# A tile's input turned on TensorE, and a second list spread over nine blocks: one edit to a windowed state-space and expert kernel

## The chip, the cores and the metric

The kernel runs on one core of a Trainium2 chip. The metric is the device time of one execution in microseconds (us). The kernel before takes 1864.97 us, the median of 3 runs (1864.04 to 1866.19).

## The reference

The input `x` is 16 x 56 x 56 tokens of 96 channels. Two layers follow each other, both with a residual. Cut to what matters:

```
n  = layernorm(x)                                    # per token, no weights
w  = layernorm(windows_7x7(n)) * ln1_w + ln1_b       # 49 tokens of a window in order
h_t = w_t @ Bm + h_(t-1) @ A                         # a scan over the 49 tokens
xr = unwindow(h @ Cm)
x  = x + xr + gelu(layernorm(xr)*ln2_w+ln2_b @ W1 + b1) @ W2 + b2
t  = layernorm(x)
p  = softmax(t @ gate_w + gate_b);  keep the two best of 4 experts, renormalise
out = x + sum over the two experts e of p_e * (gelu(t @ w1[e] + b1[e]) @ w2[e] + b2[e])
```

All is float32; the two layer norms in a row are folded into one scaling, and the weights and biases of the norms into the matrices at the start of the kernel.

## The kernel before, in words

**Tiles.** A tile is one position of the 7 x 7 window, over all 1024 windows: 49 tiles of 1024 tokens, in the order of the scan. Tokens lie on 128 partitions in 8 groups (`SUBS`), channels are 96. The program is written out engine by engine (SyncE, GpSimd, ScalarE, VectorE, TensorE). Each engine's instructions run in the order in which the program lists them, and each waits for counts of semaphores; nothing is planned or reordered by a compiler.

**Stage one** loops over periods p from -3 to 48. In one period the tile p+3 has its statistics taken (`in_stats`, `variance`, on VectorE), and GpSimd raises the variance to the power -1/2 (`rstd_of_x_and_t`). Tile p+2 is scaled (`scale_x`). Tile r = p+1 takes the step of the scan: `from_state(r)` is the product of the state before, `from_input(r)` that of the input, both into `mix_ps`; ScalarE copies the state to `h_t`; `sum_xr(r)` multiplies it by Cm (`c_aug`); VectorE takes the statistics of that product, `shift_of_r`, ScalarE normalises it (`normalise_xr`), and TensorE turns it to channels (`to_channels`, L1151). Tile p runs its MLP (`up`, `gelu`, `down`), tiles behind it their gate scores (`gate`), their place in the sorted list (`positions`), and GpSimd scatters their rows to HBM (`scatter`).

**How the input gets onto channels.** The statistics come from `x_in` (tokens on partitions, `load_x`, a ring of 5). The product needs channels on partitions: the host also delivers each tile that way (`x_raw_t`, `load_x_t`, a ring of 2). The scale of a token is then needed along the free axis on all 96 partitions. So `turn_rstd(t)` on SP waits for `rstd_xt`, saves its 1024 values to HBM (L334), waits for the landing, and reads them back broadcast to 96 partitions (L338) into `rstd_t`; `scale_x(t)` on VectorE (L848) multiplies into `x_t`.

**The start.** VectorE prepares the weights of the MLP (`first_weights`: sums and casts of high and low parts, up to `prep` 8) and the input matrix (`centred_weights`: the mean taken out of `b_aug`, `gate_sums` 2). TensorE's `gate_products` multiply matrices by the gate's weights (`gate_sums` 3), `gate_columns` (L770 to L773, VectorE) copies them into `c_aug`, `b2_col` and `d_mlp` (`gate_sums` 4). The first product of tile 0 waits for all four counts, for `x_t`, and for three rows of biases that SP copies (`bias_rows` 48: L359 into `b_aug`, L362 and L363 into `w_hi`). ScalarE issues the loads of the weights first, and `load_experts` (576 KB twice) in period -2. SP's own order at the start is: `load_x` and `load_x_t` of tiles 0 and 1, `turn_rstd(0)`, the three bias rows, `load_x` of tiles 2 to 4, `turn_rstd(1)`, five spare blocks (L370), then for each t from 2 on `load_x_t(t)`, `load_x(t+3)`, `turn_rstd(t)`.

**Stage two** loops over 103 blocks of 512 tokens sorted by their pair of experts. In a block six units run `up2`, `gelu2`, a split into high and low parts, and `down2`. TensorE turns the next block's rows once a block (`turn_t`, L1221) and the results (`turn_y2`); VectorE combines, GpSimd writes the rows out. For each block b SP issues, in this order, two up weights (L428) and two down weights (L434) into a ring of 4, and then the rows of block b+2 (`load_rows`, L416), for which it first waits until `combined` frees a buffer. Which rows and experts a block takes is read from a list (`table`): the first 48 blocks' list is made before stage one ends, the second when all tokens have been placed, in blocks 10 and 11. At block 14 (`SECOND_AT`) SP writes six pads behind the last rows of each pair (`write_pads`, L398), saves the list to HBM (L384, L385), waits for the landing (L386), reads it back (L387, L389) and waits again, all before the rows of block 16.

Of the kernel before, what the change touches and what calls it, by code (L numbers as in the profile page):

```python
# [9 lines left out]
ALU = mybir.AluOpType  # L10
# [100 lines left out]
def build_program(nc, x, x_chan, up_w, state_w, turned_w, mlp_down_w, down_w, gate_w, up_b, gate_b, down_b, ln_wb, out):  # L111
# [19 lines left out]
    with ctx:  # L131
# [122 lines left out]
        prep, act_prep, later_prep, later_rows = sem("prep"), sem("act_prep"), sem("later_prep"), sem("later_rows")  # L254
        bias_sums, bias_rows, gate_sums = sem("bias_sums"), sem("bias_rows"), sem("gate_sums")
        expert_saved, mlp_loaded = sem("expert_saved"), sem("mlp_loaded")

# [61 lines left out]
        def _(sp):  # L319
# [6 lines left out]
            def load_x_t(t):  # L326
                if t >= XT_RING:
                    sp.wait_ge(x_t_ok, t - XT_RING + 1)
                sp.dma_start(x_raw_t[:, t % XT_RING, :], x_chan[t, :, :]).then_inc(x_t_loaded[t % XT_RING], 16)

            def turn_rstd(t):

                sp.wait_ge(rstd_xt_ok, t + 1)
                sp.dma_start(rstd_rows[t, :].rearrange("(p s) -> p s", s=SUBS), rstd_xt[:, t % 2, 0, :]).then_inc(rstd_saved, 16)  # L334
                if t >= 1:
                    sp.wait_ge(x_t_ok, t)
                sp.wait_ge(rstd_saved, 16 * (t + 1))
                sp.dma_start(rstd_t[:, :], rstd_rows[t:t + 1, :].to_broadcast([C, TOK])).then_inc(rstd_t_loaded, 16)  # L338
# [14 lines left out]

            for t in range(XT_RING):
                load_x(t)
                load_x_t(t)
            turn_rstd(0)
            sp.wait_ge(prep, 3)
            sp.dma_start(b_aug[C:C + 1, 0:C], b_row[:, COL_B:COL_W1]).then_inc(bias_rows, 16)  # L359
            sp.wait_ge(zeroed, 2)  # L360
# [3 lines left out]
            for t in range(XT_RING, X_RING):  # L364
                load_x(t)
            turn_rstd(1)
            sp.wait_ge(const_step, CONSTS)
# [12 lines left out]
            def send_list(run):  # L380

                blocks = slice(0, SOON) if run == 0 else slice(SOON, BLOCKS)
                sp.wait_ge(list_step, run * (LIST_STEPS + TAKEN_STEPS) + LIST_STEPS)
                sp.dma_start(block_list[blocks, :], blk_i[blocks, :]).then_inc(list_saved, 16)  # L384
                sp.dma_start(pair_list[blocks, :], pair_1h[blocks, :, :].rearrange("p a e -> p (a e)")).then_inc(list_saved, 16)  # L385
                sp.wait_ge(list_saved, 32 * (run + 1))  # L386
                sp.dma_start(table[0:1, 3 * blocks.start:3 * blocks.stop],  # L387
                             block_list[blocks, :].rearrange("(o b) i -> o (b i)", o=1)).then_inc(list_loaded, 16)
                sp.dma_start(pair_of[:, blocks, :, :].rearrange("p b a e -> p (b a e)"),  # L389
                             pair_list[blocks, :].rearrange("(o b) i -> o (b i)", o=1).to_broadcast(  # L390
                                 [P, (blocks.stop - blocks.start) * 2 * EXPERTS])).then_inc(pairs_loaded, 16)
                sp.wait_ge(list_loaded, 16 * (run + 1))

            def write_pads():
                sp.wait_ge(pads_placed, 1)
                for k in range(TYPES):
                    at = sp.value_load(pad_at[0:1, k:k + 1], min_val=0, max_val=SPARE - BLK)
                    sp.dma_start(sorted_rows[bass.ds(at, BLK), :].rearrange("(p s) c -> p (s c)", s=BSUBS),  # L398
                                 pad_rows[:, :, :].rearrange("p s c -> p (s c)")).then_inc(padded, 16)

# [5 lines left out]

            send_list(0)
            sp.wait_ge(expert_saved, 16 * 5 * EXPERTS)
            for i in range(ROW_RING):
# [33 lines left out]
            for b in range(1, BLOCKS):  # L443
                for q in (2 * b, 2 * b + 1):
                    load_up(q)
                    load_down(q)
                if b == SECOND_AT:
                    write_pads()
                    send_list(1)
                if b + 2 == SOON:  # L450
                    all_rows_there()
                if b + 2 < BLOCKS:
                    load_rows(b + 2)
# [4 lines left out]
        def _(pool):  # L458
# [41 lines left out]
            def rstd_of_x_and_t(t):  # L500
# [4 lines left out]
                if tile(t - 4):  # L505
                    pool.wait_ge(var_ok[LN_T], t - 3)
                if 2 <= t < TILES + 2:
                    pool.wait_ge(rstd_saved, 16 * (t - 1))
                if tile(t - 6):
# [69 lines left out]
        def _(act):  # L579
# [12 lines left out]

            act.activation(y_sb[0:C, 0, 0:EXPERTS], a_aug[:, C:CG], ACT.Gelu)

            def load_experts():
# [53 lines left out]
            for p in periods():  # L649
# [29 lines left out]
                if tile(p):  # L679
                    copy_y(p, 1)  # L680
                if p == -2:
                    load_experts()
# [48 lines left out]
        def _(dve):  # L731
# [11 lines left out]

            def first_weights():
                dve.wait_ge(ones_set, 4)
                dve.wait_ge(prep, 2)
                dve.wait_ge(bias_sums, 1)
                dve.tensor_copy(b_row[:, COL_B:COL_W1], turn_ps[0:1, 0:C]).then_inc(prep, 1)
                dve.tensor_tensor(b_row[:, COL_W1:COL_E], turn_ps[0:1, BANK:BANK + HID], b_row[:, COL_W1:COL_E],
                                  ALU.add).then_inc(prep, 1)  # L750
# [16 lines left out]
            def gate_columns():  # L767
                dve.wait_ge(gate_sums, 3)
                dve.wait_ge(mlp_loaded, 16 * MLP_LOADS)
                dve.tensor_copy(c_aug[C:CG, CG:CGX], ident[C:CG, C:CG])  # L770
                dve.tensor_copy(c_aug[0:C, C:CG], mix_ps[0:C, BANK:BANK + EXPERTS])
                dve.tensor_copy(b2_col[C:CG, 0:1], mix_ps[C:CG, BANK + (1 + KB) * EXPERTS:BANK + (1 + KB) * EXPERTS + 1])
                dve.tensor_copy(d_mlp[:, :, C:CG], mix_ps[:, BANK + EXPERTS:BANK + (1 + KB) * EXPERTS].rearrange(  # L773
                    "p (k e) -> p k e", k=KB)).then_inc(gate_sums, 1)
# [67 lines left out]
            def scale_x(t):  # L842
                i = t % XT_RING
                dve.wait_ge(x_t_loaded[i], 16 * (t // XT_RING + 1))
                dve.wait_ge(rstd_t_loaded, 16 * (t + 1))
                if t >= 1:
# [129 lines left out]
            for p in periods():  # L976
# [14 lines left out]
                if p == -3:  # L991
                    scaled_weights()
                    first_weights()
                if p == -2:
                    gate_columns()
                    rank_weights()
                if tile(p - 2):
# [10 lines left out]
                if p == KNOWN + 3:  # L1008
                    list_blocks(0, 1)
                if tile(p + 2):  # L1010
                    scale_x(p + 2)
# [10 lines left out]
                if p == -3:  # L1022
                    centred_weights()
                if p == -1:
# [99 lines left out]
        def _(pe):  # L1124
# [6 lines left out]
                      start=True, stop=True).then_inc(bias_sums, 1)  # L1131
            pe.wait_ge(const_step, CONSTS)
            pe.wait_ge(gate_loaded, 16 * GATE_LOADS)
            pe.matmul(mix_ps[0:C, 0:EXPERTS], ones[0:C, 0:C], gate_raw[:, :], start=True, stop=True)
# [3 lines left out]
            def gate_products():  # L1138
                pe.wait_ge(gate_sums, 2)
                pe.wait_ge(mlp_loaded, 16 * MLP_LOADS)  # L1140
                gw = b_aug[0:C, C:CG]
                at = lambda n: slice(BANK + n * EXPERTS, BANK + (n + 1) * EXPERTS)
                pe.matmul(mix_ps[0:C, at(0)], turned[:, 0:C], gw, start=True, stop=True)
                for k in range(KB):
                    pe.matmul(mix_ps[:, at(1 + k)], turned[:, C + k * P:C + (k + 1) * P], gw, start=True, stop=True)
                pe.matmul(mix_ps[0:CG, BANK + (1 + KB) * EXPERTS:BANK + (1 + KB) * EXPERTS + 1], b_aug[0:C, :], b2_col[0:C, 0:1],
                          start=True, stop=True).then_inc(gate_sums, 1)
# [6 lines left out]
            def up(t, u):  # L1154
# [3 lines left out]
                if n == 0:  # L1158
                    pe.wait_ge(prep, 8)
                    pe.wait_ge(zeroed, 3)  # L1160
                if n >= 2:
                    pe.wait_ge(gelu_done, n - 1)
# [21 lines left out]
            def from_state(r):  # L1184
                if r == 0:
                    pe.wait_ge(gate_sums, GATE_SUMS)
                if r >= 1:
# [6 lines left out]
            def from_input(r):  # L1194
                pe.wait_ge(x_t_ok, r + 1)
                if r == 0:
                    pe.wait_ge(bias_rows, 48)
                for h in range(2):
                    ins = pe.matmul(mix_ps[0:CG, half(h)], b_aug[:, :], x_t[:, half(h)], start=(r == 0), stop=True)  # L1199
                ins.then_inc(h_summed, 1)  # L1200

            def sum_xr(r):
                pe.wait_ge(h_t_ok, r + 1)
                for s in range(SUBS):
# [28 lines left out]
            for p in periods():  # L1233
# [5 lines left out]
                if tile(r):  # L1239
                    from_input(r)  # L1240
                if tile(p):
                    up(p, 0)
# [12 lines left out]
                if tile(p):  # L1255
# [3 lines left out]
                    down(p, 3)  # L1259
                if p == -2:  # L1260
                    gate_products()
                if tile(p):
# [111 lines left out]
```

## Time and profile before

| | |
|---|---|
| median of 3 runs | 1864.97 us (1864.04 to 1866.19) |
| the profiled execution | 1863.09 us, span 1861.4 us |
| TensorE (PE) busy | 1809.9 us, 97% |
| VectorE (DVE) busy | 1527.7 us, 82% |
| ScalarE (ACT) busy | 1489.4 us, 80% |
| GpSimd (POOL) busy | 1432.4 us, 77% |
| mean DMA rate | 168 GB/s |

The profile is of one execution; its times count from the start of the span. The profiled execution took 1.7 us more than its span. A busy share is a mean over the whole run; the stages differ. Matmuls are pipelined, their ends are modelled, so TensorE's busy time is not time at its peak. `PEld` is the loading of TensorE's weights; `SPq` and `ACTq` are DMAs that SyncE and ScalarE issue, with the time of the issue and not of the transfer. In square brackets stands how long the engine was idle before an instruction, and what ended that.

### The profile page before, as it was taken

The numbers are of one execution on the slowest core, as the hardware profiler recorded it, in microseconds if no ns is written. First come the engines' busy times: TensorE is split into PE (matmuls) and PEld (weight loads), VectorE is DVE, ScalarE is ACT, GpSimd is POOL, SyncE is SP. The second block draws the span as 40 slices with busy tenths as digits, with TensorE's granted clock in tenths as the row PEclk, the third lists the DMA queues.
The fourth block names the chain that finished last, engine by engine and source line by source line (L and its number), as shares of the span: only waits on it lengthen the run. The fifth ranks groups of instructions, "written<-read, shape, count | busy, mean of one in ns | idle before, by whom it ended". The sixth has DMA issues, their size and how long they took to land.

```text
span 1861.4 us, 35592 instructions
## 1 busy us (share of the span) xinstructions
PE 1809.9 (97%) x8486; PEld 1258.2 (68%) x8486; DVE 1527.7 (82%) x6498; ACT 1489.4 (80%) x2823; POOL 1432.4 (77%) x1097
## 2 busy tenths in 40 slices
PE   5999999999999999999998999999999999999997
PEld 3566665666656666556776777777777777777775
DVE  6899999999999999987886777777777777777775
ACT  1677777777777777778997999999999999999996
POOL 3388888888888888876886878887777777777776
PEclk9999999999999999999998999999999999999999
DMA  6253443344443334335667766666666666666662
GB/s 192 84 166 121 129 125 122 110 122 126 125 125 113 121 121 127 108 124 156 203 208 233 218 214 210 212 213 204 210 210 209 209 205 205 205 205 212 214 209 82
DMA packets 139737, 312.03 MB, mean 168 GB/s; under 512 B 35066, under 2 KB 43925, under 8 KB 139530
## 3 DMA queue, kind: packets, MB, share of 16 engines
q1 hardware_dynamic: 104424, 249.10, 44.5%
q0 software_dynamic: 32000, 58.87, 9.0%
q10 hardware_dynamic: 3106, 1.78, 0.5%
q8 instruction: 70, 1.15, 0.3%
q14 instruction: 137, 1.12, 0.2%
HBM read 243.43 MB, written 67.19 MB: 167 GB/s over the span
## 4 chain that ended last, share of the span: by engine, by line
PE 53%; POOL 23%; issue 13%; DVE 7%; ACT 0%; DVEq 0%; POOLq 0%; ACTq 0%
POOL sorted_rows L522 12%; PE mix_ps L1298 8%; PE mix_ps L1300 8%; PE mix_ps L1299 8%; POOL rstd_xt L511 6%; PE turn_ps L1284 4%; PE up_ps L1284 4%; POOL rstd_r L498 4%; PE turn_ps L1285 4%; PE up_ps L1285 4%; PE turn_ps L1286 4%; PE up_ps L1286 4%; PE tok_ps L1309 4%; PE y_ps L1221 2%; DVE rows L857 1%
## 5 line engine op out<-in xcount | busy, mean ns | idle before, releaser
L570 POOL DMA_INDIRECT out<-out_sb,idx x412 | 430.3, 1045 | 240.8 <-DVE out_sb L1077 127.3
L1036 DVE TENSOR_TENSOR g_lo<-g,g_hi 128x512 fp32r<-128x512 f32 x618 | 423.9, 687 | 194.8 <-ACT g_hi L698 194.4
L522 POOL DMA_INDIRECT sorted_rows<-rows,pos x392 | 452.3, 1154 | 116.7 <-issue 102.4
L698 ACT CAST g_hi<-g 128x512 fp32r<-128x512 f32 x618 | 381.5, 617 | 13.1
L546 POOL TENSOR_TENSOR ex<-euler,rows 128x16 f32<-128x16 f32 x103 | 306.3, 2974 | 0.4
L1173 PE MATMUL y_ps<-g,d_mlp 128*100 128x512 f32 x588 | 292.7, 592 | 0.2 <-ACT g L630 0.2
L1298 PE MATMUL mix_ps<-g_hi,ew 128*96 128x512 f32 x618 | 244.7, 396 | 0.2 <-DVE g_lo L1036 0.2
L1300 PE MATMUL mix_ps<-g_lo,ew 128*96 128x512 f32 x618 | 244.5, 396 | 0.0
L1299 PE MATMUL mix_ps<-g_hi,ew 128*96 128x512 f32 x618 | 243.6, 394 | 0.0
L630 ACT ACTIVATE g<-up_ps 128x512 f32<-128x512 f32 x294 | 170.7, 597 | 64.6 <-PE up_ps L1166 54.6
L692 ACT ACTIVATE g<-up_ps 128x512 f32<-128x512 f32 x308 | 183.7, 597 | 39.8 <-PE up_ps L1286 26.9
L692 ACT ACTIVATE g<-turn_ps 128x512 f32<-128x512 f32 x310 | 184.5, 595 | 30.3 <-PE turn_ps L1286 20.6
L1164 PE MATMUL up_ps<-y_hi,w_hi 98*128 98x512 f32 x294 | 193.4, 658 | 2.7 <-DVE y_lo L980 2.6
L511 POOL TENSOR_TENSOR rstd_xt<-var_eps,neg_half 128x16 f32<-128x16 f32 (+1 forms) x53 | 145.7, 2749 | 46.7 <-DVE var_eps L811 45.7
L660 ACT COPY h_t<-mix_ps 100x1024 f32<-100x1024 f32 x49 | 49.6, 1012 | 149.0 <-PE mix_ps L1199 149.0
L706 ACT ACTIVATE y_sb<-mix_ps,ew 96x512 f32<-96x512 f32 x206 | 140.9, 684 | 21.5 <-PE mix_ps L1300 1.9
L620 ACT ACTIVATE rows<-rows,shift_t,rstd_xt 128x96 f32<-128x96 f32 x392 | 145.9, 456 | 0.0
L1284 PE MATMUL up_ps<-y_hi,ew 98*128 98x512 f32 x308 | 135.5, 440 | 7.8 <-issue 7.8
L612 ACT ACTIVATE xr_n<-mix_ps,shift_r,rstd_r 128x96 f32<-128x96 f32 x392 | 131.5, 441 | 11.0 <-DVE shift_r L830 10.7
L1284 PE MATMUL turn_ps<-y_hi,ew 98*128 98x512 f32 x310 | 136.3, 440 | 1.0 <-DVE y_lo L974 1.0
L1299 PEld LDWEIGHTS mix_ps<-g_hi,ew 128*96 128x96 f32 x618 | 101.1, 164 | 43.8
L1300 PEld LDWEIGHTS mix_ps<-g_lo,ew 128*96 128x96 f32 x618 | 99.7, 161 | 43.4
(185 smaller groups left out, 3964.5 us busy)
## 6 DMA issues: line engine op xcount, KB each, us to landing
ew<-expert_w SPq DMA_DIRECT2D x206, 384.0 KB, 4.1
ew<-expert_w SPq DMA_DIRECT2D x206, 288.5 KB, 3.6
rows<-sorted_rows SPq DMA_DIRECT2D x103, 394.0 KB
x_in<-in_x SPq DMA_DIRECT2D x49, 384.0 KB, 3.1
x_raw_t<-in_x_chan SPq DMA_DIRECT2D x49, 384.0 KB, 4.9
rstd_t<-rstd_rows SPq DMA_DIRECT2D x49, 384.0 KB, 4.0
out<-out_sb,idx POOLq DMA_INDIRECT x412
sorted_rows<-rows,pos POOLq DMA_INDIRECT x392
```

The lines of the kernel that those rows point to most:

```text
L511: pool.tensor_tensor(rstd_xt[:, t % 2, which, :], var_eps[:, 1 + which.start:1 + which.stop, :], neg_half[:, which, :], ALU.pow).then_inc( ...
L522: pool.indirect_dma_start(out=sorted_rows[:, :], out_offset=bass.IndirectOffsetOnAxis(ap=pos[:, r, s:s + 1], axis=0), in_=rows[:, r, s, :] ...
L546: pool.tensor_tensor(ex[:, b % 2, :, :], euler[:, :].rearrange("p (s e) -> p s e", s=BSUBS), rows2[:, b % IN_RING, :, COL_BELOW:COL_T], AL ...
L570: pool.indirect_dma_start(out=out_rows, out_offset=bass.IndirectOffsetOnAxis(ap=idx[:, r, s:s + 1], axis=0), in_=out_sb[:, r, s, :], in_of ...
L692: act.activation(g[:, n % G_RING, :], up_bank(n), ACT.Gelu).then_inc(gelu2_done, 1)
L698: act.copy(g_hi[:, n % PART_RING, :], g[:, n % G_RING, :]).then_inc(hi_done, 1)
L1036: dve.tensor_tensor(g_lo[:, n % PART_RING, :], g[:, n % G_RING, :], f(g_hi[:, n % PART_RING, :]), ALU.subtract).then_inc(lo_done, 1)
L1173: pe.matmul(y_ps[0:CG, :], d_mlp[:, k, :], g[:, n % G_RING, :], start=(k == 0), stop=(k == KB - 1)).then_inc(down_done, 1)
L1284: pe.matmul(up_bank(n), hi[0:KR, :], t_hi, start=True, stop=False)
L1298: pe.matmul(y2_bank(q), hi, g_hi[:, part, :], start=(k == 0), stop=False)
L1299: pe.matmul(y2_bank(q), lo, g_hi[:, part, :], start=False, stop=False)
L1300: pe.matmul(y2_bank(q), hi, g_lo[:, part, :], start=False, stop=(k == KB - 1)).then_inc(down2_done, 1)
```

## The change

Tile 0 no longer goes through HBM for its scale: VectorE multiplies `x_in` by the scale of each token into `xr_n` (`scale_first`), TensorE turns the eight groups into `up_ps`, and ScalarE copies them into `x_t` (`first_channels`). `load_x_t(0)` and `turn_rstd(0)` go; the ring counts and the semaphore counts move by one. In VectorE's period -3 `scale_first`, the bias row (`first_bias`) and `centred_weights` stand ahead, and `first_weights` moves to the end of that period. `gate_products` moves on TensorE from period -2 to behind `from_input(0)`, and writes to `tok_ps`; `gate_columns` moves on VectorE from period -2 to -1. The wait for all of `gate_sums` moves from `from_state(0)` to `sum_xr(0)`; the wait for the two rows of `w_hi` moves from `from_input(0)` to the first `up`. `load_experts` moves on ScalarE from period -2 to -1. On SP, `load_x` of tiles 0 and 1, the row of `b_aug`, `load_x_t(1)` and `turn_rstd(1)` come first, then the two rows of `w_hi`, then `load_x` of tiles 2 to 4.

In stage two SP writes one pad in each of blocks 14 to 19, saves the second list in block 20 and reads it back in block 22; the wait for its landing stands before block 46's rows.

```diff
-                if t >= 1:
+                if t >= 2:
                     sp.wait_ge(x_t_ok, t)
-                sp.wait_ge(rstd_saved, 16 * (t + 1))
+                sp.wait_ge(rstd_saved, 16 * t)
...
-            for t in range(XT_RING):
-                load_x(t)
-                load_x_t(t)
-            turn_rstd(0)
+            load_x(0)
+            load_x(1)
             sp.wait_ge(prep, 3)
-            sp.dma_start(b_aug[C:C + 1, 0:C], b_row[:, COL_B:COL_W1]).then_inc(bias_rows, 16)
+            sp.dma_start(b_aug[C:C + 1, 0:C], b_row[:, COL_B:COL_W1]).then_inc(input_bias, 16)
+            load_x_t(1)
+            turn_rstd(1)
             sp.wait_ge(zeroed, 2)
             sp.wait_ge(prep, 7)
...
             for t in range(XT_RING, X_RING):
                 load_x(t)
-            turn_rstd(1)
...
-                if b == SECOND_AT:
-                    write_pads()
+                if 0 <= b - SECOND_AT < TYPES:
+                    write_pad(b - SECOND_AT)
+                if b == SECOND_AT + TYPES:
                     send_list(1)
+                if b == SECOND_AT + TYPES + 2:
+                    read_list(1)
                 if b + 2 == SOON:
+                    sp.wait_ge(list_loaded, 32)
                     all_rows_there()
...
+            def first_channels():
+                act.wait_ge(first_turned, 1)
+                act.copy(x_t[0:C, :], up_ps[0:C, :, :].rearrange("c b n -> c (b n)")).then_inc(x_t_ok, 1)
...
-                if p == -2:
+                if p == -3:
+                    first_channels()
+                if p == -1:
                     load_experts()
...
+            def scale_first():
+                dve.wait_ge(rstd_xt_ok, 1)
+                dve.tensor_tensor(xr_n[:, :, :], x_in[:, 0, :, :], rstd_xt[:, 0, 0, :].unsqueeze(2).to_broadcast([P, SUBS, C]),
+                                  ALU.mult).then_inc(first_scaled, 1)
...
                 if p == -3:
                     scaled_weights()
-                    first_weights()
+                    scale_first()
+                    first_bias()
+                    centred_weights()
                 if p == -2:
+                    rank_weights()
+                if p == -1:
                     gate_columns()
-                    rank_weights()
...
-                if tile(p + 2):
+                if tile(p + 2) and p + 2 > 0:
                     scale_x(p + 2)
...
                 if p == -3:
-                    centred_weights()
+                    first_weights()
...
             pe.wait_ge(const_step, CONSTS)
+            pe.wait_ge(first_scaled, 1)
+            for s in range(SUBS):
+                ins = pe.transpose(up_ps[0:C, s // HALF_SUBS, sub(s % HALF_SUBS)], xr_n[:, s, :], ident[:, :])
+            ins.then_inc(first_turned, 1)
...
             def from_state(r):
-                if r == 0:
-                    pe.wait_ge(gate_sums, GATE_SUMS)
...
             def sum_xr(r):
+                if r == 0:
+                    pe.wait_ge(gate_sums, GATE_SUMS)
...
                     from_input(r)
+                if r == 0:
+                    gate_products()
```

## Rows read from the trace of the kernel before

**Rows 1.** Busy time by stretch: stretch, its length, busy of PE, PEld, DVE, ACT, POOL.

```profile
150.00:800.00 650.00, 649.28 (x2825) 398.96 (x2824) 591.77 (x3253) 478.40 (x1018) 550.77 (x431) 1.00 0.39 119
1100.00:1300.00 200.00, 200.00 (x1006) 153.18 (x1005) 156.09 (x483) 180.70 (x315) 160.40 (x114) 1.00 0.69 213
```

**Rows 2.** Timeline of TensorE around the second list: start us, length, instruction.

```profile
990.34 0.60 PE L1221 MATMUL y_ps<-ident,rows 128*96 128x128 f32 x4
...
1001.92 0.76 PE L1284 MATMUL up_ps<-y_hi,ew 98*128 98x512 f32 x1 [7.84 <-issue]
...
1009.82 0.60 PE L1221 MATMUL y_ps<-ident,rows 128*96 128x128 f32 x4
...
1019.39 0.60 PE L1221 MATMUL y_ps<-ident,rows 128*96 128x128 f32 x4
```

**Rows 3.** Timeline of SyncE's DMA issues over the same stretch.

```profile
976.49 0.35 SPq L416 DMA_DIRECT2D rows<-sorted_rows  x1
...
982.34 6.85 SPq L398 DMA_DIRECT2D sorted_rows<-pad_rows  x6
...
989.77 0.91 SPq L385 DMA_DIRECT2D pair_list<-pair_1h  x1
...
997.74 0.35 SPq L428 DMA_DIRECT2D ew<-expert_w  x1
```

**Rows 4.** DMA issues of the whole run: count, KB each, median us to landing.

```profile
ew<-expert_w SPq DMA_DIRECT2D x206, 384.0 KB, 4.1
...
sorted_rows<-pad_rows SPq DMA_DIRECT2D x11, 394.0 KB, 4.5
```

**Rows 5.** Timeline of the start, tile 0's scale and first products.

```profile
7.06 1.67 POOL L511 TENSOR_TENSOR rstd_xt<-var_eps,neg_half 128x8 f32<-128x8 f32 x1 [2.00 <-DVE var_eps L811]
...
15.27 0.32 SPq L338 DMA_DIRECT2D rstd_t<-rstd_rows  x1
...
20.96 3.70 PE L1199 MATMUL mix_ps<-x_t,b_aug 97*100 97x512 f32 x4 [4.88 <-DVE x_t L848]
...
25.76 3.74 PE L1205 MATMUL mix_ps<-c_aug,h_t 100*128 100x104 f32 x16 [1.10 <-ACT h_t L660]
```

**Rows 6.** Timeline of the start: centring, and tile 0's sum, scaling and turns.

```profile
11.15 0.61 PE L1136 MATMUL mix_ps<-b_sc,ones 96*96 96x96 f32 x2
...
13.62 0.24 DVE L762 SCALAR_TENSOR_TENSOR b_aug<-mix_ps,b_sc 96x96 f32<-96x96 f32 x1
...
31.85 0.95 DVE L821 TENSOR_TENSOR x_xr<-mix_ps,x_in 128x768 f32<-128x768 f32 x1
...
35.34 2.28 PE L1151 MATMUL turn_ps<-ident,xr_n 128*96 128x128 f32 x8 [5.83 <-ACT xr_n L612]
```

**Rows 7.** Timeline of the start: `first_weights`, and GpSimd beside it.

```profile
10.38 0.34 DVE L751 CAST w_hi<-w_sc 96x384 fp32r<-96x384 f32 x1
10.42 1.94 POOL L538 MEMSET w_lo<- 32x1920 f32 x1
10.75 1.82 DVE L753 CAST g_hi<-rows 1x384 fp32r<-1x384 f32 x1
...
12.31 1.16 POOL L539 MEMSET y_hi<- 2x1024 f32 x1
...
13.08 0.54 DVE L756 TENSOR_TENSOR w_lo<-w_sc,w_hi 96x384 fp32r<-96x384 f32 x1
```

**Rows 8.** Timeline of the start: gate columns, loads and statistics of tile 2.

```profile
16.66 0.17 DVE L773 COPY d_mlp<-mix_ps 128x12 f32<-128x12 f32 x1
...
17.57 1.53 SPq L323 DMA_DIRECT2D x_in<-in_x  x3
...
20.99 1.38 DVE L800 BATCH_NORM_STATS2 stats<-x_in 128x6 f32<-128x96 f32 x8
...
23.32 1.64 POOL L511 TENSOR_TENSOR rstd_xt<-var_eps,neg_half 128x8 f32<-128x8 f32 x1 [5.44 <-DVE var_eps L811]
```

**Rows 9.** One line's answer: the save of `rstd_xt` (L334), all 49.

```profile
DMA to landing us min/median/max: 1.4/2.9/6.5
```

More of the change, by code:

```diff
@@ L255, in build_program @@
         bias_sums, bias_rows, gate_sums = sem("bias_sums"), sem("bias_rows"), sem("gate_sums")
+        input_bias, first_scaled, first_turned = sem("input_bias"), sem("first_scaled"), sem("first_turned")
         expert_saved, mlp_loaded = sem("expert_saved"), sem("mlp_loaded")
@@ L326, in load_x_t @@
             def load_x_t(t):
-                if t >= XT_RING:
+                if t > XT_RING:
                     sp.wait_ge(x_t_ok, t - XT_RING + 1)
@@ L385, in send_list, with read_list @@
                 sp.dma_start(pair_list[blocks, :], pair_1h[blocks, :, :].rearrange("p a e -> p (a e)")).then_inc(list_saved, 16)
+            def read_list(run):
+                blocks = slice(0, SOON) if run == 0 else slice(SOON, BLOCKS)
                 sp.wait_ge(list_saved, 32 * (run + 1))
@@ L391, in send_list, with write_pad @@
                                  [P, (blocks.stop - blocks.start) * 2 * EXPERTS])).then_inc(pairs_loaded, 16)
-                sp.wait_ge(list_loaded, 16 * (run + 1))
-            def write_pads():
+            def write_pad(k):
                 sp.wait_ge(pads_placed, 1)
[L396 to L399, printed above, removed]
+                at = sp.value_load(pad_at[0:1, k:k + 1], min_val=0, max_val=SPARE - BLK)
+                sp.dma_start(sorted_rows[bass.ds(at, BLK), :].rearrange("(p s) c -> p (s c)", s=BSUBS),
+                             pad_rows[:, :, :].rearrange("p s c -> p (s c)")).then_inc(padded, 16)
             def all_rows_there():
@@ L407, in _ @@
             send_list(0)
+            read_list(0)
+            sp.wait_ge(list_loaded, 16)
             sp.wait_ge(expert_saved, 16 * 5 * EXPERTS)
@@ L506, in rstd_of_x_and_t @@
                     pool.wait_ge(var_ok[LN_T], t - 3)
-                if 2 <= t < TILES + 2:
-                    pool.wait_ge(rstd_saved, 16 * (t - 1))
+                if t == 2:
+                    pool.wait_ge(first_scaled, 1)
+                if 3 <= t < TILES + 2:
+                    pool.wait_ge(rstd_saved, 16 * (t - 2))
                 if tile(t - 6):
@@ L742, in scaled_weights, with first_bias @@
                 dve.tensor_scalar(w_sc[:, COL_W1:], w_raw[:, COL_W1:COL_E], ln_col[:, 2:3], None, ALU.mult).then_inc(prep, 1)
-            def first_weights():
+            def scale_first():
+                dve.wait_ge(rstd_xt_ok, 1)
+                dve.tensor_tensor(xr_n[:, :, :], x_in[:, 0, :, :], rstd_xt[:, 0, 0, :].unsqueeze(2).to_broadcast([P, SUBS, C]),
+                                  ALU.mult).then_inc(first_scaled, 1)
+            def first_bias():
                 dve.wait_ge(ones_set, 4)
@@ L748, in first_weights @@
                 dve.tensor_copy(b_row[:, COL_B:COL_W1], turn_ps[0:1, 0:C]).then_inc(prep, 1)
+            def first_weights():
                 dve.tensor_tensor(b_row[:, COL_W1:COL_E], turn_ps[0:1, BANK:BANK + HID], b_row[:, COL_W1:COL_E],
@@ L770, in gate_columns @@
                 dve.tensor_copy(c_aug[C:CG, CG:CGX], ident[C:CG, C:CG])
-                dve.tensor_copy(c_aug[0:C, C:CG], mix_ps[0:C, BANK:BANK + EXPERTS])
-                dve.tensor_copy(b2_col[C:CG, 0:1], mix_ps[C:CG, BANK + (1 + KB) * EXPERTS:BANK + (1 + KB) * EXPERTS + 1])
-                dve.tensor_copy(d_mlp[:, :, C:CG], mix_ps[:, BANK + EXPERTS:BANK + (1 + KB) * EXPERTS].rearrange(
+                dve.tensor_copy(c_aug[0:C, C:CG], tok_ps[0:C, 0:EXPERTS])
+                dve.tensor_copy(b2_col[C:CG, 0:1], tok_ps[C:CG, (1 + KB) * EXPERTS:(1 + KB) * EXPERTS + 1])
+                dve.tensor_copy(d_mlp[:, :, C:CG], tok_ps[:, EXPERTS:(1 + KB) * EXPERTS].rearrange(
                     "p (k e) -> p k e", k=KB)).then_inc(gate_sums, 1)
@@ L843, in scale_x @@
                 i = t % XT_RING
-                dve.wait_ge(x_t_loaded[i], 16 * (t // XT_RING + 1))
-                dve.wait_ge(rstd_t_loaded, 16 * (t + 1))
+                dve.wait_ge(x_t_loaded[i], 16 * ((t + 1) // XT_RING))
+                dve.wait_ge(rstd_t_loaded, 16 * t)
                 if t >= 1:
@@ L1141, in gate_products @@
                 gw = b_aug[0:C, C:CG]
-                at = lambda n: slice(BANK + n * EXPERTS, BANK + (n + 1) * EXPERTS)
-                pe.matmul(mix_ps[0:C, at(0)], turned[:, 0:C], gw, start=True, stop=True)
+                at = lambda n: slice(n * EXPERTS, (n + 1) * EXPERTS)
+                pe.matmul(tok_ps[0:C, at(0)], turned[:, 0:C], gw, start=True, stop=True)
                 for k in range(KB):
-                    pe.matmul(mix_ps[:, at(1 + k)], turned[:, C + k * P:C + (k + 1) * P], gw, start=True, stop=True)
-                pe.matmul(mix_ps[0:CG, BANK + (1 + KB) * EXPERTS:BANK + (1 + KB) * EXPERTS + 1], b_aug[0:C, :], b2_col[0:C, 0:1],
+                    pe.matmul(tok_ps[:, at(1 + k)], turned[:, C + k * P:C + (k + 1) * P], gw, start=True, stop=True)
+                pe.matmul(tok_ps[0:CG, (1 + KB) * EXPERTS:(1 + KB) * EXPERTS + 1], b_aug[0:C, :], b2_col[0:C, 0:1],
                           start=True, stop=True).then_inc(gate_sums, 1)
@@ L1160, in up @@
                     pe.wait_ge(zeroed, 3)
+                    pe.wait_ge(bias_rows, 32)
                 if n >= 2:
@@ L1196, in from_input @@
                 if r == 0:
-                    pe.wait_ge(bias_rows, 48)
+                    pe.wait_ge(gate_sums, 2)
+                    pe.wait_ge(input_bias, 16)
+                    pe.wait_ge(ones_set, 4)
                 for h in range(2):
@@ L1259, in _ @@
                     down(p, 3)
-                if p == -2:
-                    gate_products()
                 if tile(p):
```

## The prediction

> **What bounds the kernel now.** I read four views in this order. The busy time by stage comes first: from 150 to 800 us TensorE is busy 649.28 of 650 us, and in the expert stage 200.00 of 200 [rows 1]. So in both long stages work on other engines is cover, and two things are left that can move the end: when TensorE gets its first full tile, and holes in its row. The page's busy share by slices shows such a hole in the one that begins at 977 us, so the second view is TensorE's timeline there. The reader is to see that `turn_t` (L1221) comes once a block, 9.57 us apart afterwards (1009.82 to 1019.39), but 19.48 us apart across the hole, with 7.84 us of idle time in it and a slow matmul behind it [rows 2]. The third view, SyncE's DMA queue over the same time, tells why: the rows of one block are issued at 976.49, then SP issues six pads in one go (6.85 us), sends and reads back the second list, and issues the next block's up weights only at 997.74 [rows 3]; L1284 starts at 1001.92, 4.2 us later, about the 4.1 us which such a load takes to land [rows 2, 4]. The fourth view is the timeline of the first 45 us: what ends last for tile 0 is its input. `rstd_xt` is there at 8.73, its broadcast is issued only at 15.27, the first product of the input starts at 20.96 after a wait of 4.88 us for `x_t`, and `sum_xr(0)` starts at 25.76 [rows 5].
>
> **The second list.** The change issues one pad in each of blocks 14 to 19, the list in block 20, the reading in block 22. An SP pad is 6.85/6 = 1.14 us [rows 3]. By the regular spacing the rows after 976.49 would go out at 986.06, the up weights one issue (1.14) later at 987.2, and land at 991.3; TensorE wanted them at 1001.92 - 7.84 = 994.08, which leaves 2.8 us of slack. The pad does not use that slack: between the last weight load of a block and the next rows SP waits for `combined` (four issues of 1.14 behind 976.49 are out by 981.4, the next rows go at 986.06: 4.7 us of waiting, of which a pad takes 1.14 and the list, two issues with the second 0.91 long, about 1.5). `read_list` finds its list saved two blocks, 19 us, earlier. Its first user is block 48. So I cost the six pads and the list at nothing; without that cover each would delay the rows by its own issue time, still under the slack of 2.8. What goes is the whole excess of that one block: 19.48 - 9.57 = **-9.9 us**. It is not given back, for TensorE is busy all the time behind it [rows 1]. Bounds: -9.9 if all is hidden, 0 if the hole only moves. I take -9.9.
>
> **Tile 0 on TensorE.** What the change removes from tile 0 is real: no save, no broadcast, no `scale_x`. `scale_first` is a product of 128x768; the nearest row is the sum in `take_xr` (L821, the same shape), 0.95 us; twice the 0.54 of L756 (384 columns) would make it 1.1. Eight turns cost 2.28 (the same eight of tile 0, L1151; I bound it below by half) [rows 6]. So 8.73 + 0.95 + 2.28 gives 12.0, and the copy to `x_t`, the bias row and `centred_weights` let `from_input(0)` start near 13.5 instead of 20.96. Were this the end of it, the change would gain 7 us here.
>
> But `sum_xr(0)` now waits for `gate_sums` at 4, which is `gate_columns`, and the diff moves `gate_columns` on VectorE from period -2 to period -1. There it stands behind `in_stats` of **tile 2**, which waits for `x_in(2)`. On SP that load is queued behind `turn_rstd(1)`, whose save waits for tile 1's `rstd_xt` and whose broadcast waits for the save to land; and tile 1's statistics stand on VectorE behind `first_weights`. Everything that these waits hold (VectorE's whole stream, and the statistics of r(0)) is late with them. Step by step from 12.0:
>
> - two centring products on TensorE (0.61 each, overlapped: 0.9) and two VectorE instructions with the hand-over (0.24 and less, 0.4): 13.3 [rows 6]; `dev_x`, 0.1.
> - `first_weights`: three operations at 0.54 and two casts at 0.34 = 2.3, to 15.7 [rows 7]. Before, the cast of `b_hi` took 1.82, but it ran while GpSimd's memset (10.42 to 12.36) did, and `w_hi`'s cast, four hundred columns as well, took 0.34 outside one. The last memset ends at 13.47, before either cast now.
> - tile 1: statistics to `rstd_xt`, as from 20.99 to 24.96: 4.0, to 19.7 [rows 8].
> - SP: the save lands in 2.9 at the median (1.4 to 6.5) [rows 9], to 22.6. Then the broadcast and two rows of `w_hi` go out before `x_in(2)`; before, the broadcast and three rows took 15.27 to 17.57, so now 1.7: issued at 24.3.
> - `x_in(2)` lands in at most 3.4 (17.57 to the 20.99 at which its statistics started): 27.7; statistics to variance 2.3 (20.99 to 23.32): 30.0 [rows 5, 8].
> - `gate_columns`, four copies at 0.17: 30.7, and TensorE starts `sum_xr(0)` at **30.8, 5.0 us later than at 25.76**.
>
> The early `from_input(0)` (3.70) and the five gate products (about 2) are over near 19.5 and so bring nothing; the 11 us up to 30.8 are their cover. Behind `sum_xr(0)` the order of all engines is as before (`scale_x(1)` finds its broadcast landed, SP's spare blocks go out 2 us later and still end first), so the 5 us go through to the first `up` and to the end, since TensorE is then full. Moving `load_experts` behind `normalise_xr(0)` puts two issues on ScalarE where it waited for the turns anyway; the weights are cast a whole period later. I cost that at 0, at most 0.4. Bounds of the delay: with a save of 1.4, turns at half and nothing else lost, +2.4; with the cast blocked again (+1.5) and a save as slow as tile 0's 6.5 (+3.6), +10.1. I take +5.0, for the queues are emptier than in the run before: the two `x_raw_t` loads and the experts' weights are gone from the first 10 us.
>
> The cast is where the skill has a rule: in the Trainium skill, "SBUF — State Buffer", section "Who interferes with whom", a VectorE cast in a two-port mode and a GpSimd instruction lock each other out for the whole instruction. The trace agrees: the cast that began at 10.75 ended at 12.57, just behind the memset's 12.36 [rows 7]. By the rule the cast is short now; by the bare row of 1.82 the delay would be 6.5 and the sum -3.4.
>
> **The sum.** -9.9 + 5.0 = -4.9. The profiled execution took 1863.09 (span 1861.4 and 1.7 around it), which gives 1858.2; the median of the runs lies 1.9 above the profiled one, so the forecast is 1864.97 - 4.9 = **1860.0**.
>
> **The rivals.**
>
> A: *the input gain comes through.* If `x_in(2)` were in time, `gate_columns` would end 0.7 behind the gate products, `sum_xr(0)` would start near 20.3, and the time would be 1864.97 - 5.5 - 9.9 = 1849.6. For it speaks that `x_t` is ready 7 us sooner; against it SP's order, which puts the load behind the turn of tile 1. Chance 0.06.
>
> B: *the turn of tile 1 meets a loaded queue.* A save of 6.5 and a blocked cast give +10.1 and 1865.2: no change. For it: tile 0's own save took that long. Against: the loads that filled the queue then are gone. With halves of it, 1862 to 1865; chance 0.14.
>
> C, the other side: *each pad stands in front of the weights.* A pad is 394 KB on the same SP queue as the up weights. If the up weights began to land only when a pad of 4.5 us [rows 4] was through, each of the six blocks would be late by 4.5 - 2.8 = 1.7, 10.2 in all, and the time 1864.97 + 5.0 - 9.9 + 10.2 = 1870.3. It decides from 2.8 us of extra landing time a block. Against it: the pad goes out about 4.7 us before the weights. The Trainium skill ("DMA: Bandwidth & Descriptors", "Queues, rings and completion order") has each engine take the descriptors of a ring in their order, which is this mechanism; in the trace of before the six pads end 9 us ahead of the weights, so no row shows it. Chance 0.06.
>
> D: *it doesn't do what it says.* If the reading in block 22 holds SP as it did, the hole of 9.9 stays, and the time is 1869.9. The save is then two blocks old; chance 0.04.
>
> **How the numbers follow.** The forecast has 0.70. A measurement of this kernel can tell 0.2%, 3.7 us, from no change: faster means under 1861.2. The forecast's own spread (delay of 3 to 7.5) is 1858 to 1862.5, with some four fifths of it under that bound: 0.56, and A's 0.06, and a little for a delay below 3: 0.63. Within 0.2%: the rest of the forecast, 0.13, and B, 0.14, less rounding: 0.27. Slower: C and D, 0.10. The range leaves out A, C and D and the upper end of B: 1856.8 to 1864.6.
>
> **What would show it.** Right: L1221 stays 9.6 apart through blocks 14 to 23, with a pad behind each; TensorE has a long idle stretch between about 19.5 and 30.8, ended by VectorE's `gate_columns`; VectorE sits idle before the statistics of tile 2, ended by the DMA of `x_in`; all from `sum_xr(0)` on lies 5 us later than before. Wrong: `sum_xr(0)` before 25.76, a hole anywhere in blocks 14 to 23, or a `x_in(2)` that lands before 25.

## The result, and the profile after

The changed kernel takes 1859.43 us (median of 8 runs, 1857.66 to 1860.1), the kernel before 1865.07 in 8 runs beside it: a ratio of 0.9967, 95% interval 0.9956 to 0.9978, or 5.6 us. The forecast was 1860.0. The profiled execution took 1857.66, the shortest of the eight, with a span of 1855.7, 5.7 shorter than before's; the forecast of it, 1858.2, is 0.5 off.

The hole is the time between two `turn_t` in which TensorE waited for late weights. The timeline of TensorE where it was (start, length; `turn_t` is line 1253 now):

```profile
985.03 0.60 PE L1253 MATMUL y_ps<-ident,rows 128*96 128x128 f32 x4
...
994.62 0.60 PE L1253 MATMUL y_ps<-ident,rows 128*96 128x128 f32 x4
...
1004.17 0.60 PE L1253 MATMUL y_ps<-ident,rows 128*96 128x128 f32 x4
```

The 19.48 of [rows 2] has become 9.59 and 9.55. The busy time by stretch says the same of all six pads' blocks: TensorE has 60.00 of 60 us, while the DMA engines' share, the last number but one, is 0.81; in the kernel before, in blocks without pads, it is 0.69 (the second row of [rows 1]).

```profile
980.00:1040.00 60.00, 60.00 (x303) 45.99 (x302) 47.80 (x151) 54.24 (x95) 48.48 (x36) 1.00 0.81 253
```

SyncE's queue shows where the work went: one pad (L399) behind the last weights of a block, where SP then still waits for `combined` (1.7 us by the view of its waits), and the list in two short pairs, two blocks apart (against [rows 3]):

```profile
985.30 0.34 SPq L437 DMA_DIRECT2D ew<-expert_w  x1
986.42 0.37 SPq L399 DMA_DIRECT2D sorted_rows<-pad_rows  x1
989.21 0.34 SPq L419 DMA_DIRECT2D rows<-sorted_rows  x1
...
1043.03 0.42 SPq L384 DMA_DIRECT2D block_list<-blk_i  x1
1043.50 0.31 SPq L385 DMA_DIRECT2D pair_list<-pair_1h  x1
...
1062.15 0.32 SPq L390 DMA_DIRECT2D table<-block_list  x1
1062.52 0.34 SPq L392 DMA_DIRECT2D pair_of<-pair_list  x1
```

And the timeline of the start, against [rows 5] and [rows 8]:

```profile
8.69 0.96 DVE L761 TENSOR_TENSOR xr_n<-x_in,rstd_xt 128x768 f32<-128x768 f32 x1 [1.57 <-POOL rstd_xt L520]
...
9.80 1.91 PE L1160 MATMUL up_ps<-ident,xr_n 128*96 128x128 f32 x8 [1.56 <-DVE xr_n L761]
...
13.62 0.35 DVE L775 CAST g_hi<-rows 1x384 fp32r<-1x384 f32 x1
...
17.34 1.64 POOL L520 TENSOR_TENSOR rstd_xt<-var_eps,neg_half 128x8 f32<-128x8 f32 x1 [4.40 <-DVE var_eps L833]
...
19.00 0.35 SPq L335 DMA_DIRECT2D rstd_rows<-rstd_xt  x1
...
20.43 0.32 SPq L339 DMA_DIRECT2D rstd_t<-rstd_rows  x1
...
22.05 1.53 SPq L324 DMA_DIRECT2D x_in<-in_x  x3
...
25.83 1.38 DVE L822 BATCH_NORM_STATS2 stats<-x_in 128x6 f32<-128x96 f32 x8 [6.66 <-DMA x_in<-in_x]
...
28.65 0.17 DVE L795 COPY d_mlp<-tok_ps 128x12 f32<-128x12 f32 x1
...
28.88 3.74 PE L1237 MATMUL mix_ps<-c_aug,h_t 100*128 100x104 f32 x16 [10.50 <-DVE d_mlp L795]
```

The last line is `sum_xr(0)`: TensorE stood 10.5 us before it, and what released it is the last copy of `gate_columns`. It starts at 28.88, 3.1 later than at 25.76 [rows 5]. Two rows above it VectorE stands 6.66 us before the statistics of tile 2, released by the load of `x_in`, which SP issued only at 22.05.

### The profile page after: what moved, and what is told of

Its sections match the earlier page's. It is cut to its first block, busy times and chain, and to the rows that moved or that the text cites. A ratio compares the mean times of both kernels' runs of the same rounds, so it can differ in the third digit from the quotient of the medians.

```text
span 1855.7 us, 35606 instructions
## 1 busy us (share of the span) xinstructions
PE 1809.8 (98%) x8494; PEld 1259.4 (68%) x8494; DVE 1524.8 (82%) x6498; ACT 1490.6 (80%) x2824; POOL 1431.6 (77%) x1097
## 3 DMA queue, kind: packets, MB, share of 16 engines
q8 instruction: 70, 1.15, 0.2%
## 4 chain that ended last, share of the span: by engine, by line
PE 54%; POOL 23%; issue 12%; DVE 7%; ACT 0%; DVEq 0%; POOLq 0%; ACTq 0%
POOL sorted_rows L531 12%; PE mix_ps L1330 8%; PE mix_ps L1332 8%; PE mix_ps L1331 8%; POOL rstd_xt L520 6%; PE turn_ps L1316 4%; PE up_ps L1316 4%; POOL rstd_r L505 4%; PE turn_ps L1317 4%; PE up_ps L1317 4%; PE turn_ps L1318 4%; PE up_ps L1318 4%; PE tok_ps L1341 4%; PE y_ps L1253 2%; DVE rows L879 1%
```

## The experiments

The first four kernels were timed in one batch with the kernel before at 1864.75, the last four in another with it at 1865.59; beside the changed kernel it had 1865.07. So medians of different batches compare to within 0.8 us.

**Each part alone.** `list_only` is the kernel before with the SP side of the second list from the change, `input_only` the changed kernel with that side put back:

```diff
# list_only, on the kernel before (input_only: the reverse, on the changed kernel)
-                if b == SECOND_AT:
-                    write_pads()
+                if 0 <= b - SECOND_AT < TYPES:
+                    write_pad(b - SECOND_AT)
+                if b == SECOND_AT + TYPES:
                     send_list(1)
+                if b == SECOND_AT + TYPES + 2:
+                    read_list(1)
```

> The kernel before with the second list spread as in the change (one pad in each of blocks 14 to 19, the list in block 20, the reading in block 22), and the start left as before. Theory (the two parts add; the list's whole hole goes): sum_xr(0) starts at 25.8 us, turn_t stays 9.6 us apart through blocks 13 to 23, and the time is 9.9 us under before, about 1855.1. Rival (the spread pads cost something in each of their blocks, and the gain measured came partly from the start): a gain of 5.7 or less.

Measured: 1854.56 against 1864.75 for the kernel before beside it, ratio 0.9951 (0.9938 to 0.9965): 10.2 us by the medians, 6.5 to 11.6 by the interval, as the theory says and more than the rival's 5.7; `turn_t` is 9.54 to 9.59 apart from 974.58 to 1041.55.

> The changed kernel with the second list put back as before (six pads, saving, waiting and reading in block 14). Theory: sum_xr(0) starts at 28.9 us as in the changed kernel, the hole of about 8 us in block 14 is back, and the time is 2.4 to 4.3 us over before, 1867.5 to 1869.4 (2.4 is what the first up was late in the changed kernel's trace, 4.3 what its second stage was late). Rival (the new start gains time): under 1865.

Measured: 1869.19, ratio 1.0023 (1.0014 to 1.0032): 4.4 us slower (2.6 to 6.0 by the interval), at the upper end of what was expected. The hole is back, in TensorE's timeline:

```profile
995.28 0.60 PE L1246 MATMUL y_ps<-ident,rows 128*96 128x128 f32 x4
...
1006.58 0.76 PE L1309 MATMUL up_ps<-y_hi,ew 98*128 98x512 f32 x1 [7.54 <-issue]
...
1014.52 0.60 PE L1246 MATMUL y_ps<-ident,rows 128*96 128x128 f32 x4
```

The two add: -10.2 + 4.4 = -5.8, and the whole change gave -5.6. So the change is a gain of about ten and a loss of about four, and by the medians the second list alone is the better.

**The order of SP's loads.** `load_first` moves three loads:

```diff
             load_x_t(1)
+            for t in range(XT_RING, X_RING):
+                load_x(t)
             turn_rstd(1)
...
-            for t in range(XT_RING, X_RING):
-                load_x(t)
             sp.wait_ge(const_step, CONSTS)
```

> The changed kernel with SP's loads of x_in for tiles 2 to 4 moved ahead of turn_rstd(1). Theory (sum_xr(0) waits for gate_columns, which stands behind the statistics of tile 2, whose load stands behind the turn of tile 1's scale): x_in(2) lands before 17, VectorE takes tile 2's statistics when tile 1's scale is there (near 19.2), gate_columns ends near 22.1, sum_xr(0) starts near 22.2 instead of 28.9, and the time is about 6.7 under the changed kernel, 1852.7. Rival (the start is late because of first_weights and the turning itself, the order of the loads does not matter): sum_xr(0) stays at 27 or later, and the time within 2 us of the changed kernel.

Measured: 1852.06, ratio to the kernel before 0.9933 (0.992 to 0.9947), 7.4 under the changed kernel's median. Nothing else was touched, and `sum_xr(0)` starts 6.7 sooner than in the changed kernel, where the theory puts it:

```profile
22.20 3.74 PE L1237 MATMUL mix_ps<-c_aug,h_t 100*128 100x104 f32 x16 [3.82 <-DVE d_mlp L795]
```

**`gate_columns` sooner.** `gate_first` adds to that:

```diff
-                if p == -1:
-                    gate_columns()
...
                 if p == -3:
                     first_weights()
+                if p == -2:
+                    gate_columns()
```

> As load_first, and gate_columns moved on VectorE from behind tile 2's statistics in period -1 to the end of period -2. Theory: gate_columns ends near 19.9, sum_xr(0) starts near 20.0, 8.9 us sooner than in the changed kernel, and the time is about 1850.5; the state h_t and the gate products are there by 18.4. Rival (behind sum_xr(0) tile 1's scaled input or tile 2's statistics end last): the first up comes no sooner than in load_first, time 1852.7.

Measured: 1849.66, ratio 0.9921 (0.9908 to 0.9935), the fastest version here: 15.1 us under the kernel before beside it. `sum_xr(0)` starts at 19.98, still released by `gate_columns`; its wait is down to 1.59.

```profile
19.98 3.74 PE L1237 MATMUL mix_ps<-c_aug,h_t 100*128 100x104 f32 x16 [1.59 <-DVE d_mlp L795]
```

`gate_only` has the second edit without the first.

> The changed kernel with gate_columns moved to the end of VectorE's period -2 and SP's loads left as the change has them. Theory (two things wait for x_in of tile 2: gate_columns, and VectorE's statistics of r(0), which stand behind tile 2's): sum_xr(0) starts near 20.0, but the statistics of r(0) start only when tile 2's are done, near 28.1 instead of 32.7, so 4.5 us come back, time 1854.9. Rival (gate_columns alone was late): all of gate_first's gain comes, 1849.7.

Measured: 1852.59, ratio 0.9934 (0.992 to 0.9947), 2.3 under what the theory gave. It is 2.9 short of `gate_first` by the medians, but the two intervals overlap, so here the trace decides: the first `up` starts at 39.08, in `gate_first` at 36.88. The timeline shows both waits apart: the sum no longer waits for the load, and the statistics of r(0) still do, behind tile 2's on VectorE.

```profile
19.73 3.74 PE L1237 MATMUL mix_ps<-c_aug,h_t 100*128 100x104 f32 x16 [1.58 <-DVE d_mlp L795]
...
25.25 1.38 DVE L822 BATCH_NORM_STATS2 stats<-x_in 128x6 f32<-128x96 f32 x8 [5.57 <-DMA x_in<-in_x]
...
27.42 1.41 DVE L822 BATCH_NORM_STATS2 stats<-mix_ps 128x6 f32<-128x96 f32 x8
```

In the changed kernel that third row stands at 32.66. So 5.2 us came back and not 4.5; the other 1.6 of the 2.3 are not explained (the section on the hardware has a spread of that order).

**What made the hole.** The old block 14 did three things in a row: pads, saving with a wait, reading with a wait. `pads_at_once` puts back only the first, `list_at_once` only the other two:

```diff
# pads_at_once
-                if 0 <= b - SECOND_AT < TYPES:
-                    write_pad(b - SECOND_AT)
+                if b == SECOND_AT:
+                    for k in range(TYPES):
+                        write_pad(k)
# list_at_once
                 if b == SECOND_AT + TYPES:
                     send_list(1)
-                if b == SECOND_AT + TYPES + 2:
                     read_list(1)
+                    sp.wait_ge(list_loaded, 32)
```

> The changed kernel with all six pads in block 14 again, the list still saved in block 20 and read in block 22. Theory (SP can be late in one block by its wait for combined and the slack of the up weights together, about 4.1 + 2.8 = 6.9 us in the changed kernel's trace, before TensorE stands still): six pads take 6.85 us on SP, the up weights go out 4.1 late and land about when TensorE wants them; a hole of 0 to 2 us, time 1859.4 to 1861.4. Rival (the pads made the hole, the list's round trip was hidden): a hole of 8 us or more, 1867.4 or more.

Measured: 1860.01, ratio 0.9972 (0.9961 to 0.9982), within the expected 2 us, and 2.6 over `list_at_once` and `pad_in_front` of the same batch. The hole is 1.5 us of idle time, and the block 11.27 long instead of 9.57:

```profile
998.48 0.60 PE L1254 MATMUL y_ps<-ident,rows 128*96 128x128 f32 x4
...
1003.70 0.47 PE L1317 MATMUL up_ps<-y_hi,ew 98*128 98x512 f32 x1 [1.49 <-issue]
...
1009.75 0.60 PE L1254 MATMUL y_ps<-ident,rows 128*96 128x128 f32 x4
```

> The changed kernel with the second list saved, waited for, read back and waited for again in block 20; the pads stay one to a block. Theory (excess over the slack): from the first save to the next rows SP took 7.4 us in the kernel before (989.23 to 996.59), the rows go out about 3.6 late and the up weights land just in time: a hole of 0 to 1 us, time 1859.4 to 1860.4. Rival (the list's round trip through HBM made the hole): 8 us or more, 1867.4 or more.

Measured: 1857.46, ratio 0.9961 (0.9947 to 0.9974), no slower than the change; that it is faster is not shown, for the intervals overlap. SP's waits (who waited for what, us in total, times, longest) show the round trip paid, and TensorE shows none of it: from 1035 to 1060 it is busy 25.00 of 25 us.

```profile
SPq L390 <- DMA pair_list<-pair_1h: 2.6, 1, 2.6
...
SPq L418 <- DMA table<-block_list: 1.3, 1, 1.3
```

Each alone costs 1.7 or nothing, both together 9.9: neither rival holds. What counts is how late SP's next rows go out, against the 9.57 us after the last ones, over the slack of 2.8 that the prediction worked out:

| kernel | rows go out, regular | late | over 2.8 | TensorE idle |
|---|---|---|---|---|
| `list_at_once` | 1049.09, 1046.47 | 2.6 | none | none |
| `pads_at_once` | 998.26, 993.86 | 4.4 | 1.6 | 1.49 |
| before, both | 996.59, 986.06 | 10.5 | 7.7 | 7.84 |

That is 7.84 of the 9.9. Most of the other 2.1 come behind the hole, where the granted clock of TensorE (the last number but two below) is 0.50, the 1.2 GHz level. In the kernel before, the work from L1284 at 1001.92 to L1286 at 1006.10 takes 4.18 us; behind the 1.49 us of `pads_at_once`, where the granted clock reads 1.00, the same work takes 2.32 (1003.70 to 1006.02).

```profile
1001.92:1005.00 3.08, 3.08 (x9) 2.23 (x10) 0.14 (x1) 1.22 (x2) 1.93 (x2) 0.50 0.91 294
```

**A pad in front.** `pad_in_front` moves each pad from behind a block's weights to ahead of them:

```diff
             for b in range(1, BLOCKS):
+                if 0 <= b - SECOND_AT < TYPES:
+                    write_pad(b - SECOND_AT)
                 for q in (2 * b, 2 * b + 1):
                     load_up(q)
                     load_down(q)
```

> The changed kernel with each pad put directly ahead of its block's first up weights instead of behind its last down weights. Theory (the slack of 2.8 us takes a pad's issue of 1.14 and the 1.6 us which 394 KB need at 250 GB/s): no hole or holes of under 0.3 in blocks 14 to 19, time within 2 us of 1859.4. Rival (a pad in front holds the weights until it has landed, 4.5 us): 1.7 us or more in each of the six blocks, 1869 or more.

Measured: 1857.45, ratio 0.9959 (0.9945 to 0.9972), no hole: `turn_t` is 9.54 to 9.59 apart from 975.25 on. Behind the pads the up weights land in 4.2 at the median and 5.5 at most; in the changed kernel, over the same blocks, in 4.2 and 6.2. So a pad in front costs them nothing that shows, and rival C falls even in the order that favours it.

## Why the prediction was right

**The second list** (-9.9): right in place and size. The slack of 2.8 is borne out by the table above. The cover, the time that SP waits for `combined`, was taken too large: 4.7, where the trace of before has 3.7 (982.34, the first pad, to 986.06) and a pad's block of the changed kernel 2.8 (986.42 to 989.21). It was still more than a pad's 1.14, so nothing hung on it. The prediction took the 9.9 whole and did not say that about 2 of them were lost at TensorE's lower clock behind the hole.

**What delays tile 0** (the wait for `gate_columns`, behind tile 2's statistics, behind `turn_rstd(1)` on SP): right; `load_first` takes one link out and gets back 7.4 of 1859.43, `gate_first` takes out both and gets back 9.8. The early `from_input(0)` was at 12.89 and brought nothing, as said.

**The size of the delay** (+5.0): too large in the trace, 3.1 at `sum_xr(0)`. The mis-sized term is the save of tile 1's scale: taken at the median 2.9 [rows 9], it landed in 1.4 (19.00 to 20.43). The steps up to tile 1's `rstd_xt` came to 18.98 instead of 19.7. The turns end at 11.71 for 12.0. The centring takes 1.15 to the end of `dev_x` for 1.4; the 0.61 of [rows 6] is both instructions of one product, and the other product has 0.45. `first_weights` takes 2.1 for 2.3. Against that `x_in(2)` took 3.8 to land, for 3.4.

`b_hi`'s cast took 0.35 (13.62), where it took 1.82 before; the memset beside which it ran before is over by then, the last one ends at 12.95. The rule of the Trainium skill, "SBUF — State Buffer", section "Who interferes with whom", by which a VectorE cast in a two-port mode and a GpSimd instruction lock each other out, would have it so. Both traces agree with it (1.82 beside the memset, 0.35 outside), and no run here moves the cast alone.

The 5.0 was to go through to the end unchanged. In the changed kernel's trace the first `up` is only 2.4 late (44.18 for 41.75), and the first `up2` of stage two 4.3 (854.29 for 850.02), of which 1.1 are a fall of the clock that the trace of before does not have (last section). In the four other traces with the same start, `input_only` and the three of the list and the pads, the first `up` is 3.2 to 4.6 late. So that the profiled execution came within 0.5 us is in part luck. Over whole executions the start costs 4.4 (2.6 to 6.0, from `input_only`'s interval), and the 5.0 lies within that.

**The rivals.** A fell as it was forecast to: SP's order was what stood against it. With that order changed the time is 1852.1 (`load_first`), and with `gate_columns` moved as well it is A's, 1849.7 for 1849.6 (`gate_first`). B needed a loaded queue, which tile 1's save did not meet. D did not come: list and pads cost TensorE nothing.

## What to carry to other kernels

Before a step is made faster, follow in each queue what now stands ahead of the thing it feeds: an early result is worth nothing while its consumer waits for something queued behind a wait on an in-order engine. A load with no conditions of its own belongs ahead of every wait in its queue. A burst on a queue costs only its excess over the slack of one round, so cut it in pieces that each fit, and do not add the pieces' prices. A hole can cost more than its idle time: here 7.84 us without work were followed by about 2 us lost at the lower clock.

## What the runs showed of the hardware that was not expected

**A 4 KB save to HBM took between 1.4 and 6.5 us, short where the DMA engines stood idle and long where they were busy.** From 17 to 20.5 us in the changed kernel the DMA engines' share is 0.05 or less, and the save landed in 1.4; in the kernel before the view gives 1.16 and 0.98 over the 6.5 us which tile 0's save took. No run changes that load alone.

```profile
19.00:20.50 1.50, 0.00 (x0) 0.00 (x0) 0.17 (x1) 0.00 (x0) 0.00 (x0) 1.00 0.05 3
```
```profile
8.70:12.00 3.30, 1.82 (x6) 0.71 (x4) 2.23 (x4) 0.00 (x0) 3.24 (x3) 1.00 1.16 250
12.00:15.30 3.30, 1.31 (x7) 1.31 (x7) 3.23 (x15) 0.00 (x0) 1.46 (x2) 1.00 0.98 187
```

**The same instructions take a microsecond or two more or less from one execution to the next.** `from_state(1)` at the start, four matmuls, took 2.50 in the changed kernel and 3.62 in `gate_first`, with nothing edited in it. From `sum_xr(0)` to the first `up` it is 15.3 us in the changed kernel and 16.0 to 17.5 in the others that only moved it as a whole. The granted clock reads 1.00 over both stretches, so the cause is not shown. The first of these rows is the changed kernel's, the second `gate_first`'s:

```profile
40.52 2.50 PE L1220 MATMUL mix_ps<-h_t,a_aug 96*100 96x512 f32 x4
```
```profile
31.63 3.62 PE L1220 MATMUL mix_ps<-h_t,a_aug 96*100 96x512 f32 x4
```

At the end of stage one TensorE waits 1.79 us for `y_lo` in both kernels. In the changed kernel the granted clock (the last number but two) then fell to about half, the 1.2 GHz level, and reads 0.54 over 3.6 us; in the kernel before, over the same instructions, it stayed at 1.00:

```profile
843.60:847.20 3.60, 3.60 (x9) 2.20 (x9) 2.82 (x21) 3.25 (x9) 3.23 (x3) 0.54 0.69 250
```
```profile
839.40:843.00 3.60, 3.53 (x14) 2.55 (x15) 3.41 (x23) 2.43 (x6) 2.93 (x4) 1.00 0.95 333
```

From that wait's end to the first `up2` it is 11.66 us (842.63 to 854.29) against 10.55 (839.47 to 850.02): 1.1 us for the fall. Five of the ten traces have it: in three it costs 1.1, in `list_only` and `pads_at_once`, where it lasts longer, 2.7. Differences of a microsecond or two between two single traces are therefore read from the row that the edit moves, and from the timings, not from the ends of the spans.
